# A buffer of probabilities with room for 640 columns a tile, in a gated cross-attention and mixture-of-experts layer

## What was changed

In each partition w_att is allocated with 2 x 4 x 5 x 128 = 5,120 f32 columns in place of 2 x 4 x 590 = 4,720, so 20,480 bytes in place of 18,880. The probabilities still lie in its first 4,720 columns, 590 a tile, by the same formulas. The buffers allocated behind it in the source (qk_hi to w_s and on, halves and pt among them) start 1,600 bytes further on. The clearing of w_att from column 3,072 on covers 2,048 columns in place of 1,648.

```diff
-        w_att = sb("w_att", [P, 2 * QT * PADDED])
+        w_att = sb("w_att", [P, 2 * QT * KT * P])
...
-        probs = w_att[:, :].rearrange("p (a t k c) -> p a t k c", a=2, t=QT, k=KT)
+        probs = w_att[:, 0:2 * QT * PADDED].rearrange("p (a t k c) -> p a t k c", a=2, t=QT, k=KT)
```

## The computation

```python
# x: (2, 512, 128), ctx: (2, 77, 128), 8 heads of 128
def attention(x, latents):                       # x is ctx here, latents the normalised tokens
    xn, ln = layernorm(x) * g_media + b_media, layernorm(latents) * g_lat + b_lat
    q = ln @ Wq + bq
    k, v = split(concat([xn, ln], axis=1) @ Wkv + bkv)      # 77 + 512 = 589 keys
    attn = softmax(einsum('bhid,bhjd->bhij', q * 128 ** -0.5, k))
    return merge_heads(einsum('bhij,bhjd->bhid', attn, v)) @ Wo + bo

x = x + tanh(g_xattn) * attention(ctx, layernorm(x))
x = x + tanh(g_ffn) * ffn(layernorm(x))          # a shared SwiGLU and the best 2 of 8 experts
```

## The kernel as it stood

| | |
|---|---|
| time, median of 3 runs | 254.62 us |
| the profiled execution: its time, its span | 252.55 us, 250.8 us |
| granted clock of TensorE, mean | 0.992 |
| busy, TensorE (matmuls) | 231.6 us, 92% |
| busy, VectorE | 213.1 us, 85% |
| busy, ScalarE | 161.3 us, 64% |
| busy, GpSimd | 85.8 us, 34% |
| transposing DMAs from halves to pt | 64, median 3.3 us from issue to landing |
| chain of waits: TensorE, VectorE, issue, DMA | 38%, 24%, 17%, 9% |

### Profiler output for the unedited kernel

How to read it: one execution, slowest core, us unless ns; L and a number is a source line. 1 busy time by engine, 2 the same in 40 slices (tenths; PEclk the granted TensorE clock), 3 DMA queues, 4 the chain that set the end, 5 groups by cost and what they waited for, 6 DMA issues and landing times.

```text
span 250.8 us, 6604 instructions
## 1 busy us (share of the span) xinstructions
PE 231.6 (92%) x2212; PEld 154.3 (62%) x2212; DVE 213.1 (85%) x504; ACT 161.3 (64%) x305; POOL 85.8 (34%) x121
## 2 busy tenths in 40 slices
PE   7799999899999999999969897979999999999992
PEld 3664554576666766676747575656666656666562
DVE  1799899988899988899988974884789998878786
ACT  2499897586668766678746594454665556565651
POOL 8300000433312333214338033079674941232310
PEclk9999999999999999999999998999999999999999
DMA  6980000466876668767697668466000000100001
GB/s 231 410 360 1 1 0 0 85 123 132 167 133 123 125 126 164 147 123 140 129 138 141 117 130 120 94 117 126 4 0 0 3 0 0 44 0 0 0 1 42
DMA packets 71546, 23.81 MB, mean 95 GB/s; under 512 B 67758, under 2 KB 71015, under 8 KB 71399
## 3 DMA queue, kind: packets, MB, share of 16 engines
q1 hardware_dynamic: 71328, 23.47, 44.4%
q10 hardware_dynamic: 199, 0.09, 0.1%
HBM read 6.26 MB, written 0.52 MB: 27 GB/s over the span
## 4 chain that ended last, share of the span: by engine, by line
PE 38%; DVE 24%; issue 17%; DMA 9%; ACT 8%; POOL 2%; DVEq 1%; ACTq 0%; POOLq 0%
DMA pt<-halves 9%; PE ps_o L912 6%; DVE x_tok L849 6%; DVE halves L683 5%; PE ps_s L912 5%; DVE v_lo L826 5%; PE ps_s L914 5%; PE ps_s L913 5%; ACT g_hi L538 4%; PE ps_o L914 4%; PE ps_o L913 4%; PE ps_t L1016 3%; POOL halves L302 2%; PE ps_t L919 2%; DVE g_lo L831 2%
## 5 line engine op out<-in xcount | busy, mean ns | idle before, releaser
L302 POOL TENSOR_SCALAR halves<-w_att,scaled 128x590 f16<-128x590 f32 x48 | 37.3, 794 | 113.6 <-DVE scaled L677 113.6
L440 ACT ACTIVATE w_att<-w_att,shift 128x589 f32<-128x589 f32 (+1 forms) x64 | 49.8, 780 | 38.2 <-DVE w_att L668 38.2
L668 DVE TENSOR_SCALAR_CACHE_REDUCE w_att<-ps_s 128x589 f32<-128x589 f32 (+1 forms) x64 | 49.0, 765 | 12.8 <-PE ps_s L914 12.8
L912 PE MATMUL ps_o<-pt,v_hi 118*128 118x128 f16 x256 | 48.3, 222 | 9.2 <-DMA pt<-halves 8.5
L683 DVE SCALAR_TENSOR_TENSOR halves<-w_att,scaled,halves 128x590 f16<-128x590 f32 x64 | 54.0, 863 | 1.1 <-POOL halves L302 1.1
L914 PE MATMUL ps_o<-pt,v_lo 118*128 118x128 f16 x256 | 47.8, 220 | 0.0
L913 PE MATMUL ps_o<-pt,v_hi 118*128 118x128 f16 x256 | 47.8, 220 | 0.0
L912 PE MATMUL ps_s<-kv_hi,g_hi 128*128 (+2 forms) x128 | 37.5, 294 | 0.6 <-DVE w_att L668 0.6
L913 PE MATMUL ps_s<-kv_lo,g_hi 128*128 (+2 forms) x128 | 37.4, 292 | 0.0
L533 ACT ACTIVATE v_hi<-ps_s 128x512 f32<-128x512 f32 x36 | 21.5, 597 | 22.4 <-PE ps_s L914 22.3
L912 PEld LDWEIGHTS ps_o<-pt,v_hi 118*128 (+1 forms) x256 | 25.1, 98 | 13.0 <-DMA pt<-halves 7.7
(11 more groups left out here) (169 smaller groups left out, 489.8 us busy)
## 6 DMA issues: line engine op xcount, KB each, us to landing
w_s<-in_w_ffn SPq DMA_DIRECT2D x1, 3456.0 KB, 15.7
pt<-halves SPq DMA_TRANSPOSE x64, 3.3
x_tok<-in_x SPq DMA_DIRECT2D x2, 256.0 KB, 4.5
w_att<-in_wk_t SPq DMA_DIRECT2D x1, 512.0 KB, 4.5
w_att<-in_wq_t SPq DMA_DIRECT2D x1, 512.0 KB, 5.4
w_att<-in_wv_t SPq DMA_DIRECT2D x1, 512.0 KB, 6.9
pt<-in_L_xattn_Wo SPq DMA_DIRECT2D x1, 512.0 KB, 8.1
out<-x_tok SPq DMA_DIRECT2D x1, 256.0 KB, 2.4
```

Source lines behind the costliest of these rows:

```text
L302: pool.tensor_scalar(halves[:, p, t, :, 0, 0:KB], probs[:, p, t, :, :], scaled[:, p * QT + t:p * QT + t + 1], 1.0, ALU.mult, ALU.mult).the ...
L440: act.activation(e, e, ACT.Exp, scale=-1.0, bias=shift[:, c], accum_out=denom[:, c]).then_inc(exp_done, 1)
L668: dve.tensor_scalar(w_att[:, bass.ds((p * QT + t) * PADDED, KEYS)], ps_s[bank][:, 0:KEYS], -EXP_SCALE, None, ALU.mult, ALU.min, accum_out= ...
L912: pe.matmul(dst, w[0], x[0], start=start, stop=False)
```

## Timing with the edit

Run time went down by 3.3%.

The kernel takes 245.35 us (median of 4 runs, 243.8 to 246.38) against 254.32 us before (4 runs, 252.26 to 256.73): a ratio of 0.967, with an interval of 0.958 to 0.976. It is faster by about 9 us. The predicted 253.2 us was wrong, and the range of 248.5 to 256.0 did not hold the time.

What follows compares the result with a forecast made beforehand. The prediction took TensorE to bound the kernel between 46 and 176 us, waiting on the turned probabilities. Clearing counted 0 and shorter transfers 1.4 us: 254.6 - 1.4 = 253.2 us, range 248.5 to 256.0 in 8 of 10 cases.

Steps and rivals of the forecast that it cites:

- no instruction gets dearer: Whole kernel: only bases behind w_att move, by 1,600 bytes, so splits, exponentials and matmuls should cost what they cost.
- GpSimd's longer clearing costs nothing: Kernel start: clearing 400 more columns adds 0.36 us on GpSimd, off the path while TensorE warms up until 5.76 us: 0.
- the transfer term: Transposing DMAs, 46 to 176 us: better placed rows might shorten transfers, 4.3 us at most, a third taken: 1.4 us.
- 13 waits: TensorE's matmuls waiting for the turned probabilities, 8.5 us in all; each was to shorten by at most 0.33 us.
- The discount to a third: On the 4.3 us: most transfers may not change and TensorE has little idle time left, giving 1.4 us.
- TensorE has little idle time left: Between 46 and 176 us: TensorE busy for 36.71 of 39.00 us, then 33.78 of 35.00, a reason for taking a third.
- The rival that the prediction named: Transposing DMAs: a fifth or more shorter, nearly all waits removed, ending at 247 us; faster by over 1% had chance 0.30.
- the 8.5 us of waits: Between 46 and 176 us: TensorE's matmuls wait 8.5 us in 13 waits for the turned probabilities.

## Review

### Why the prediction was wrong

**The main cause.** The transposing DMAs read their source rows in packets of 256 bytes. Before the change the source buffer, `halves`, began 192 bytes behind a multiple of 256 bytes, so that every packet straddled such a boundary; the change moved it onto one. Unused buffers moved the ends separately in the kernel before, with w_att and its clearing as they were. With the source alone moved onto a boundary the kernel took 245.12 us against 253.26 (0.969), which is all of the gain; with the target, `pt`, alone moved onto one 253.42 against 253.26 (0.999); with both moved to an odd multiple of 256 it took 244.29 us (0.963). The transfers' median from issue to landing fell from 3.3 to 2.8 us. The packet records of the traces show how. The median of the 65,536 packets is 18 ns in all eight kernels that were run, but before the change 21% of them took over 20 ns, with a mean of 22.5 ns; after it 0.6%, with a mean of 19.5. With the source at a multiple of 256 and the target not, it was 0.7% and 19.3 ns; with the source 128 or 32 bytes off, 19% and 22.5 ns. The packets of one transfer lay within 1.43 us before and 1.09 us after (medians of the 64 transfers).

The Trainium skill, DMA: Bandwidth & Descriptors, "How a descriptor splits into AXI transactions", says that a transaction has to begin at a 256-byte-aligned address, so that a descriptor that doesn't begin at one has its first transaction begin at the boundary below, and pays for bytes that it doesn't use. On where the boundary lies, these runs agree (0.963 at an odd multiple of 256, 1.000 at one of 128). Counted by that section's rule, and if each packet is one descriptor, an estimate is 8 beats for 256 aligned bytes, and 9, 12 or 14 when they begin 32, 128 or 192 bytes behind. The runs do not show that grading: all three land in 3.3 us. Nor do they show any cost where the misaligned end is the one written. With the source 32 bytes behind and the target 192 the kernel took 253.17 us against 252.93 (1.001), with the source 128 behind 253.67 (1.000).

**That no instruction gets dearer** held: the same instructions stand on each engine, and the matmuls, exponentials and splits keep their mean durations, but for GpSimd's split, whose mean went from 794 to 912 ns; GpSimd has 2% of the chain of waits before and after.

**That GpSimd's longer clearing costs nothing** held. It took 0.33 us more. The first transposing DMA of the profiled execution was issued 2.1 us later after the change (48.3 against 46.2 us), but that isn't shown to be the clearing. It goes with TensorE's granted clock near the start. In the kernel after the change it is 0.69 from 8 to 12 us:

```profile
8.00:12.00 4.00, 4.00 (x27) 4.00 (x28) 2.33 (x14) 1.47 (x3) 1.85 (x4) 0.69 1.20 457
```

and in the kernel with the target alone moved, which clears as few columns as before, it is 0.75, and that kernel's first transposing DMA is issued at 48.5 us, as late as after the change:

```profile
8.00:12.00 4.00, 4.00 (x29) 4.00 (x30) 2.17 (x14) 1.58 (x4) 2.09 (x4) 0.75 1.20 458
```

The kernel before had 1.00 there. Of the eight profiled executions five had a lower clock there, 0.51 to 0.77, and their first transpose at 48.3 to 48.6 us; three had 1.00 and 46.2 to 46.4 us. Source on a boundary or off it occurs in both groups. One of the four executions of the kernel after had a mean granted clock of 1.000, so the long clearing does not bring the fall about each time.

**The step that failed is the size of the transfer term.** The prediction saw that the transfers might get shorter and priced this as a tenth off 3.3 us, at most 0.33 us in each of 13 waits, of which it took a third: 1.4 us, and so 253.2 us. The kernel took 245.35 us, about 9 us less than before. Three things were off. The landing fell by 0.5 us, 15%, and not by a tenth. The discount to a third stood for a doubt whether placing matters at all; no row could settle it, so it was the weight of two outcomes and not a size. And "13 waits, at most 0.33 us each, 4.3 us in all" is no upper bound, for two reasons that the trace before already showed. The premise behind it, that TensorE bounds this stage and waits only now and then, was off with it: the transfer was 35.6% of the chain of waits from 80 to 110 us, and not there at all after the change.

First, the transfer lies in a closed round. The chain of waits of the kernel before, from 83 to 93 us (start us, us, what; L668 is VectorE's row maximum, L683 its low half of the split, L912 to L914 are the matmuls of the scores ps_s and of the weighing ps_o, L1016 turns the rest of the keys, and "issue" is time with no wait that the profile shows):

```profile
83.49 0.52 issue
84.01 0.08 DVE w_att L668
84.09 0.87 DVE halves L683
84.96 0.02 issue
84.98 3.27 DMA pt<-halves
88.25 0.35 issue
88.60 0.23 PE ps_o L912
...
89.68 0.63 PE ps_t L1016 x8
90.31 0.22 PE ps_s L912
...
91.28 0.52 issue
91.80 0.08 DVE w_att L668
91.88 0.81 DVE halves L683
92.69 0.02 issue
92.70 3.33 DMA pt<-halves
```

VectorE's low half releases the transfer, the transfer releases the weighing, TensorE in its order comes from there to the next scores, and they release VectorE's row maximum and low half again. Each round of 7.7 us, one unit of four tiles, holds one transfer in full, that of its first tile, so each round gets shorter by what this transfer gets shorter, until another limit takes over. The first tile's transfers landed after 3.28 us before and 2.72 after (medians of 16), 0.56 us less, and the round got 0.58 us shorter (7.73 to 7.15), where TensorE's own work took over. The shares by line of the same chain, 80 to 110 us, before:

```profile
by line: DMA pt<-halves 35.6%; issue 12.5%; PE ps_o L912 11.1%; DVE halves L683 10.5%; PE ps_t L1016 8.4%; PE ps_s L914 6.9%; PE ps_s L912 6.8%; PE ps_s L913 6.7%; PE ps_o L914 6.1%; PE ps_o L913 5.9%; DVE w_att L668 2.1%; DVEq L667 0.4%
```

and after:

```profile
by line: PE ps_o L912 16.9%; PE ps_o L914 16.0%; PE ps_o L913 15.2%; PE ps_s L912 14.4%; PE ps_s L913 14.3%; PE ps_s L914 14.2%; PE ps_t L1016 8.4%; PE ps_o L1090 0.7%; issue 0.2%
```

Second, the wait that is named is shorter than what it costs. TensorE before the change, around one wait (start us, duration us, what, idle before):

```profile
95.77 0.20 PE L913 MATMUL ps_s<-kv_lo,g_hi 128*128 x1
95.80 0.20 PE L914 MATMUL ps_s<-kv_hi,g_lo 128*128 x1
96.39 0.23 PE L912 MATMUL ps_o<-pt,v_hi 118*128 118x128 f16 x1 [0.39 <-DMA pt<-halves]
```

and at the same place of a unit after the change:

```profile
94.97 0.20 PE L913 MATMUL ps_s<-kv_lo,g_hi 128*128 x1
95.00 0.20 PE L914 MATMUL ps_s<-kv_hi,g_lo 128*128 x1
95.04 0.22 PE L912 MATMUL ps_o<-pt,v_hi 118*128 118x128 f16 x1
```

From start to start it is 0.59 us before and 0.04 after: 0.55 us lost, of which 0.39 is told as idle, since the pipelined matmul ahead still counts as busy for its 0.20 us. In the stretch from 46 to 110 us the matmuls show 6 waits with 2.2 us in all, while seven rounds took 0.58 us longer each than after the change, 4.1 us. This is also why the prediction's remark that TensorE has little idle time left misled: from 46 to 85 us it was busy for 36.71 us with 405 matmuls before, and for 38.15 us with 425 after, though that stage began 2.1 us later.

**A part outside the sum: TensorE's clock.** From 110 us on the waits of the kernel before are longer: 6.3 us in 7, up to 2.0 us, against 2.0 us in 4 in the whole kernel after. They and the clock are what the traces show for the 5.1 us by which the last units got shorter. In the profiled execution TensorE stood idle for 1.47 us until 152.45 us:

```profile
152.45 0.23 PE L912 MATMUL ps_o<-pt,v_hi 118*128 118x128 f16 x1 [1.47 <-DMA pt<-halves]
```

Soon after it the granted clock fell to the lower of its two levels, 1.2 GHz, for part of the first and nearly all of the second of these stretches:

```profile
154.00:156.00 2.00, 2.00 (x14) 1.20 (x14) 0.00 (x0) 1.48 (x2) 0.43 (x1) 0.63 0.68 128
156.00:158.00 2.00, 2.00 (x16) 1.45 (x14) 1.53 (x3) 0.88 (x2) 0.00 (x0) 0.52 0.00 0
```

That is 1.7 us of full clock not had ((1 - 0.63) x 2 + (1 - 0.52) x 2). After the change the clock was 1.00 from 120 to 176 us. Whether the waits bring the fall about is open. The longest of them, 2.05 us until 128.15 us, was not followed by one: the clock stayed at 1.00 until 154 us. And one later execution of the kernel before had a mean granted clock of 1.000 and took 250.47 us. Against the 243.8 us that the kernel after took at 1.000, 6.7 us are left with the clock equal (one execution of each), so the clock seems a small part of the difference.

**The rival that the prediction named** had the right mechanism: shorter transfers that remove nearly all of the 8.5 us of waits and end at 247 us. It asked for a fifth less; 15% was enough, and the time was 245.35 us. That it came within 2 us is in part luck: it too was summed from the named waits, which fell by 6.5 us where the time fell by about 9. The prediction had also tied the gain to both ends and to multiples of 512 bytes; only the source counts, and 256 is enough.

What stays open is why only about a fifth of the straddling packets take longer. Straddling alone does not do it, and busy engines beside it do not either. With the source 32 bytes behind a boundary, none of the 1,205 packets that began from 116.25 to 117.5 us took over 18 ns, right behind a transfer with packets of up to 955 ns, while VectorE, ScalarE and GpSimd were busy for 1.48, 1.50 and 1.50 us of the 1.50 us from 116.0 on. With the target alone moved, one transfer at 55 us was like it. No run was made to find out what sets these apart.

### What to carry to other kernels

Place the source of a transposing DMA in SBUF at a multiple of 256 bytes, and keep its rows multiples of that; in this kernel it is worth 3%, and 64 bytes of an unused buffer do it, with no need to enlarge anything. When a transfer stands in the chain of waits once in each round of a loop, price a shorter transfer by the number of rounds, up to the next limit of the round, and not by the idle time that the waiting engine shows. And where a change moves addresses alone, look at how the packets' durations are spread, not just at their median: a fifth of them took over 20 ns beside a median of 18, and that was there to be seen before the change.

### What the runs showed of the hardware

- A transposing DMA from SBUF to SBUF is slower when its source packets of 256 bytes straddle a 256-byte boundary: 3.3 against 2.8 us for a block of 128 rows of 2,048 bytes, with 19 to 21% of the packets over 20 ns against 0.6 to 0.7%. Where the target lies (192 bytes behind a boundary, or on one) makes no difference that can be seen: 0.999 (0.996 to 1.003).
- No dependence on how far off the start is can be seen: 32, 128 and 192 bytes behind a boundary gave 253.17, 253.67 and 252.93 us.
- Straddling packets aren't always slow: one stretch of 1,205 of them had none over 18 ns, with VectorE, ScalarE and GpSimd busy.
- The granted clock of TensorE from 8 to 12 us differed between profiled executions: 0.51 to 0.77 in five against 1.00 in three, with the first transposing DMA at 48.3 to 48.6 against 46.2 to 46.4 us. Kernels with the source on a boundary and off it are in both groups.
- Of two idle stretches of TensorE in one execution, 2.05 us was followed by no fall of the clock and 1.47 us by one to 1.2 GHz.
